# Cross-attention scores of two heads on two row tiles of TensorE, as pairs in two PSUM banks

## The chip, the core and the metric

One core of a Trainium2 chip. The metric is the device time of one execution in microseconds (us), as the median of several executions. TensorE (PE in the profile) runs matmuls and loads their stationary operand with separate weight loads (PEld); VectorE (DVE), ScalarE (ACT) and GpSimd (POOL) work on SBUF and PSUM; SyncE (SP) issues most DMAs. PSUM has eight banks of 512 float32 columns on 128 partitions.

## The reference, cut to what matters

A decoder layer on x of 8 batches x 256 tokens x 256 features: a self-attention with a radial kernel, a cross-attention with 16 heads of 16 features over a context of 256 tokens, and a top-2 mixture of 8 experts. Each part has a layer norm ahead and a residual behind. The change touches the scores of the cross-attention:

```python
q = (query @ Wq + bq).reshape(N, Lq, H, D)       # H = 16, D = 16
k = (keys @ Wk + bk).reshape(N, -1, H, D)
energy = jnp.einsum('nqhd,nkhd->nhqk', q, k)
energy = jnp.where(mask == 0, neg, energy)
attn = jax.nn.softmax(energy / sqrt(D), axis=-1)
out = jnp.einsum('nhqk,nkhd->nqhd', attn, v)
```

## The kernel before

The program is written engine by engine, with semaphores. `attention(core, name, eng, it)` is one iteration of a software pipeline over the 8 batches (iterations -1 to 9); each `at(lag, stage)` call runs a stage for the batch `it - lag`, and the order of these calls is the order of instructions on each engine. After it comes the expert part in tiles of 128 rows; its indices are made by small VectorE and TensorE steps (`routing_...`, `table_product`) that run inside iterations 8 and 9.

The scores are needed in float32 quality, so q and k are split into a high and a low half, and a head's 16 features become 3 x 16 = 48 rows of contraction (high-high, high-low, low-high). SyncE copies them with DMAs from `cq_hi`, `cq_lo`, `ck_hi`, `ck_lo` into `q_stack` and `k_stack` (L1108, L1111). In `k_stack` rows 0 to 47 hold head c = 0 of a pair i and rows 48 to 95 head c = 1. `q_stack` has a plane for each c in which the rows of the other head are zero, set once by GpSimd (L594), so that one product over 96 rows gives one head.

The scores are made twice. First with queries on the partitions, for the row maxima: `st_scores` (L1276, L1279), one tile n = 2i + c for each head, 16 per batch. A tile is one bank: a product of an identity with the bf16 mask (512 columns) writes it, two products of 256 columns add the scores, and VectorE takes the maxima (L1287). `st_maxima` turns the maxima, splits them, and two DMAs (L1315) put them as rows 96 and 97 under `q_stack`; `k_stack` has ones there. Then `st_exps` makes the scores again with keys on the partitions (L1333, L1336: mask and two products over 98 rows), and ScalarE takes the exponential (L1348) into `exp_ring`. Both use banks 3 to 6 in turn, so a tile waits for the reader of the tile four before it. `st_weighted` (L1365) multiplies four heads at a time with the values: 32 columns of weights for each head, on four column tiles of TensorE, in float32, which the trace shows as two matmul records for each product.

In the text S, E and W stand for tiles of `st_scores`, `st_exps` and groups of `st_weighted`. In an iteration from 2 to 6, TensorE runs, with L1023 the split products of all projections: `st_rbf`, S, output, E, transposes, E, `st_rbf_out`, E, W0, E, ck projection, E, transposes, W1, E, S, cq projection, transposes, S, W2, S, k projection, S, q and value projections, norms, W3, S, transposes, S, router, cross value, maxima, transposes, S.

Of the kernel before, what the change touches and what calls it, by code (L numbers as in the profile page):

```python
# [20 lines left out]
H = 16  # L36
# [14 lines left out]
QROWS = 2 * 3 * HD  # L51
# [252 lines left out]
def plan_even_stacks(core):  # L304

    sb = partial(buffer, core)
    core.q_stack, core.k_stack, core.v_aug = ([sb(f"{n}0", shape, dt), None] for n, shape, dt in (
        ("q_stack", [KT, H // KT, S], F32R), ("k_stack", [H // KT, S], F32R), ("v_aug", [KT, H, 32], F32)))
    core.hi["k"], core.lo["k"] = sb("k_hi", [KT, S], F32R), sb("k_lo", [KT, S], F32R)


def plan_odd_stacks(core):

    sb = partial(buffer, core)
    core.q_stack[1] = sb("q_stack1", [KT, H // KT, S], F32R)
# [131 lines left out]
def make_events(core):  # L447
# [5 lines left out]
    for n in ("const_pool const_vec weights_split masks_ready neg_mask prior_pool stacks_zero "  # L453
# [4 lines left out]
    core.m["stacked"] = dma("m_stacked", 2)  # L458
# [7 lines left out]
        s_tile=16, t_tile=16, av=4,  # L466
# [3 lines left out]
        cv=2, maxed=16, m_hi=1, m_lo=1, exp=16, av_out=2, r_heads=2, headsN=2, hT_hi=1, hT_lo=1,  # L470
# [114 lines left out]
def setup_stacks(core, e):  # L585
    E = core.E
    for p in range(2):
        for r in range(2):
            row = QROWS + r
            e.dma_start(core.k_stack[p][row:row + 1, :, :].bitcast(F32),  # L590
                        core.one_rows[0:1, :].bitcast(F32).rearrange("a (o s) -> a o s", o=1)
                        .to_broadcast([1, H // KT, S])).then_inc(E["prior_pool"], 16)
    for p in range(2):
        e.memset(core.q_stack[p][:, :, :, :].bitcast(F32), 0.0).then_inc(E["stacks_zero"], 1)  # L594
# [38 lines left out]
def setup_over(core, e):  # L633
    E = core.E
    e.wait_ge(E["prior_pool"], 64)
# [89 lines left out]
def attention(core, name, eng, it):  # L725
# [49 lines left out]
    scores(1, 3)  # L775
    at(3, st_output)
    exps(2, 0, 1)
    if ahead:
        scores(1, 4, 5)
# [11 lines left out]
    exps(2, 2, 3, 4)  # L791
    if ahead:
        scores(1, 6, 7)
    at(0, st_rbf_out)
    if ahead:
        scores(1, 8)
    if name == "gpsimd" and 3 <= it.v < 7:
        split_first(core, eng, 2 * (it.v - 3))
    exps(2, 5, 6)
# [5 lines left out]
    exps(2, 7)  # L805
# [3 lines left out]
    exps(2, 8, 9)  # L809
    if ahead:  # L810
        scores(1, 9, 10)
    at(0, st_normalise, 1)
    exps(2, 10)
# [5 lines left out]
    exps(2, 11)  # L819
    if ahead:  # L820
        scores(1, 11)
# [3 lines left out]
    if ahead:  # L825
        scores(1, 12, 13)
    at(2, st_weighted, 1)
    exps(2, 12)
# [3 lines left out]
    exps(2, 13, 14, 15)  # L832
# [14 lines left out]
    if not ahead:  # L847
        scores(1, 4, 5)
    at(0, st_project, "cq")
    at(-1, st_transpose, "xnT")  # L850
    if not ahead:
        scores(1, 6)
    at(2, st_weighted, 2)
    if not ahead:
        scores(1, 7, 8, 9)
    at(-1, st_project, "k")
    if not ahead:
        scores(1, 10, 11)
# [5 lines left out]
    if not ahead:  # L864
        scores(1, 12, 13)
    at(3, st_router_transpose)
    at(2, st_heads_transposed)
    scores(1, 14, 15)
# [17 lines left out]
    scores(0, 0, 1, 2)  # L886
# [142 lines left out]
def st_project(core, name, eng, b, it, which):  # L1029
# [64 lines left out]
    elif name == "sync" and which in ("ck", "cq"):  # L1094
# [4 lines left out]
        if which == "cq" and isinstance(b.v, int) and b.v < 2:  # L1099
            eng.wait_ge(core.E["stacks_zero"], b.v + 1)  # L1100
        parts = (hi, hi, lo) if which == "cq" else (hi, lo, hi)
        for r in (0, 1, 2) if which == "cq" else (0, 2, 1):
            if parts[r] is lo:
                split.wait(eng, b, apart=core.apart)
            for c in range(KT):
                rows = slice((3 * c + r) * HD, (3 * c + r + 1) * HD)
                if which == "cq":
                    core.q_stacked.at(eng.dma_start(core.q_stack[b.p][rows, c, :, :].bitcast(F32),  # L1108
# [152 lines left out]
def st_scores(core, name, eng, b, it, n):  # L1261
    q_stack, k_stack = core.q_stack[b.p], core.k_stack[b.p]
    i, c = n // 2, n % 2
    ps = core.psum[3 + n % 4]
    if name == "tensor":
        if n == 0:
# [15 lines left out]
    elif name == "vector":  # L1282
        if n == 0:
# [911 lines left out]
```

## Time and profile before

| | |
|---|---|
| median of 3 runs | 636.39 us (635.74 to 636.68) |
| span of the profiled execution | 635.7 us |
| TensorE matmuls busy | 587.5 us, 92% |
| VectorE, ScalarE, GpSimd busy | 367.9, 333.5, 225.7 us |
| mean granted TensorE clock | 0.966 of 2.4 GHz |

The profiled execution's span lies 0.7 us under the median of the runs. The attention pipeline runs from the start to about 355 us, the experts from there to the end. Line numbers (L1276) are those of the listing above. Matmuls overlap in their records: a record begins when TensorE takes the instruction and ends when its last result is modelled to arrive, so the distance from start to start gives the cost of one in a stream, and the duration its latency.

### The profile page before, as it was taken

What the parts mean: (1) busy time and instruction counts of PE and PEld (TensorE: products, weight loads), DVE (VectorE), ACT (ScalarE), POOL (GpSimd) and SP (SyncE); (2) the same over time, 40 slices, a digit from 0 to 9 for tenths busy, and PEclk for the clock granted to TensorE, in tenths of its full rate; (3) what the DMA queues carried; (4) which work ended last, traced back from release to release, by engine and by line L of the source; (5) the groups of instructions that cost most, each with busy time, mean ns of one, the idle gap of its engine ahead of it and who ended that gap; (6) DMA issues with size and microseconds to landing.
All of it is one profiled execution on the core that took longest, in us unless ns stands there. A gap on an engine that the chain in (4) does not pass through costs nothing.

```text
span 635.7 us, 15168 instructions
## 1 busy us (share of the span) xinstructions
PE 587.5 (92%) x4851; PEld 540.2 (85%) x4852; DVE 367.9 (58%) x920; ACT 333.5 (52%) x787; POOL 225.7 (35%) x283
## 2 busy tenths in 40 slices
PE   4878799999999999998978799999999999999992
PEld 3767788889798888877666799999999999999992
DVE  3638567768676776858778877574232332323321
ACT  4432365555637455552454774555656556565560
POOL 8512212211312221110103815533554555545532
PEclk9859899999999999999979899999999999999997
DMA  7392909154290916427069855666676676766741
GB/s 224 101 107 78 116 4 101 20 74 80 32 121 1 116 38 74 79 37 104 30 196 312 291 191 168 179 180 214 178 211 201 178 225 174 212 201 181 222 96 23
DMA packets 55430, 85.34 MB, mean 134 GB/s; under 512 B 6416, under 2 KB 44144, under 8 KB 55376
## 3 DMA queue, kind: packets, MB, share of 16 engines
q1 hardware_dynamic: 46368, 73.59, 47.9%
q0 software_dynamic: 7616, 10.26, 8.5%
q10 hardware_dynamic: 1392, 0.79, 0.4%
q8 instruction: 32, 0.52, 0.4%
q14 instruction: 22, 0.18, 0.1%
HBM read 62.44 MB, written 9.31 MB: 113 GB/s over the span
## 4 chain that ended last, share of the span: by engine, by line
PE 79%; DVE 7%; DMA 5%; ACT 3%; issue 3%; SPq 2%; POOL 1%; POOLq 0%; ACTq 0%; DVEq 0%
PE bank L2096 21%; PE bank L2136 17%; PE bank L1023 15%; PE bank L1365 4%; PE bank L1333 4%; PE bank L1336 4%; PE bank L1276 4%; PE bank L1279 4%; PE bank L989 2%; PE bank L2060 1%; DVE row_max L1287 1%; DMA exp_ring<-L_attn_Wo 1%; DMA q_stack<-cq_lo 1%; DMA slots_in<-xn_rows,gather_now 1%; DMA experts_w<-L_ffn_W 1%
## 5 line engine op out<-in xcount | busy, mean ns | idle before, releaser
L2096 PE MATMUL bank<-slots_t,w_now 128*128 128x128 f32 x1248 | 145.7, 275 | 0.0
L2096 PEld LDWEIGHTS bank<-slots_t,w_now 128*128 128x128 f32 x1248 | 142.4, 192 | 0.0
L2106 ACT ACTIVATE hid<-bank,b_tile 128x128 f32<-128x128 f32 x312 | 88.9, 367 | 53.2 <-PE bank L2096 48.7
L2116 DVE TENSOR_TENSOR hid_lo<-hid,hid_hi 128x1024 fp32r<-128x1024 f32 x39 | 47.8, 1226 | 107.3 <-ACT hid_hi L2113 101.1
L2049 POOL DMA_INDIRECT out<-y,scatter_now x39 | 65.0, 1666 | 111.9 <-DMA out<-y,scatter_now 76.9
L1287 DVE TENSOR_REDUCE row_max<-bank 128x2 f32<-128x512 f32 x128 | 81.1, 681 | 6.7 <-PE bank L1279 5.9
L2136 PE MATMUL bank<-experts_w,hid_hi 128*128 x624 | 83.1, 285 | 0.0
L1348 ACT ACTIVATE exp_ring<-bank 128x512 f32<-128x512 f32 x128 | 67.5, 606 | 24.9 <-PE bank L1336 24.9
L2136 PEld LDWEIGHTS bank<-experts_w,hid_hi 128*128 128x128 f32 x624 | 76.3, 188 | 0.0
L1279 PE MATMUL bank<-k_stack,q_stack 96*128 96x256 f32 x256 | 67.4, 377 | 0.0
L1336 PE MATMUL bank<-q_stack,k_stack 98*128 98x256 f32 x256 | 66.1, 378 | 0.0
L1336 PEld LDWEIGHTS bank<-q_stack,k_stack 98*128 98x128 f32 x256 | 50.6, 198 | 3.4
L1279 PEld LDWEIGHTS bank<-k_stack,q_stack 96*128 96x128 f32 x256 | 50.2, 196 | 3.5
L922 POOL TENSOR_SCALAR rstd<-moments 128x2 f32<-128x2 f32 x24 | 8.3, 345 | 125.0 <-DVE moments L919 124.9
L2113 ACT ACTIVATE hid_hi<-hid 128x512 fp32r<-128x512 f32 x78 | 49.3, 633 | 4.7
L1276 PE MATMUL bank<-mask_q,ident_bf 128*128 128x512 bf16 x128 | 49.8, 389 | 2.0 <-DMA q_stack<-cq_lo 2.0
L2034 POOL DMA_INDIRECT slots_in<-xn_rows,gather_now x39 | 41.9, 1075 | 25.8 <-POOL gather_now L2031 15.1
L1333 PE MATMUL bank<-mask_k,ident_bf 128*128 128x512 bf16 x128 | 50.2, 392 | 0.0
L2031 POOL COPY gather_now<-gather_idx 128x1 uint32 x39 | 42.6, 1092 | 10.0 <-DVE jump L1883 10.0
L2136 PE MATMUL bank<-experts_w,hid_lo 128*128 x312 | 43.1, 280 | 0.0
L2066 ACT ACTIVATE slots_t<-bank 128x256 f32<-128x256 f32 x39 | 15.0, 384 | 53.0 <-PE bank L2060 53.0
L2136 PEld LDWEIGHTS bank<-experts_w,hid_lo 128*128 128x128 f32 x312 | 39.5, 188 | 0.0
(276 smaller groups left out, 1039.5 us busy)
## 6 DMA issues: line engine op xcount, KB each, us to landing
w_now<-L_ffn_W SPq DMA_DIRECT2D x39, 1024.0 KB
experts_w<-L_ffn_W SPq DMA_DIRECT2D x8, 1024.0 KB
k_stack<-ck_hi SPq DMA_DIRECT2D x32, 128.0 KB, 4.1
q_stack<-cq_hi SPq DMA_DIRECT2D x32, 128.0 KB, 6.6
ctx_in<-ctx SPq DMA_DIRECT2D x8, 256.0 KB, 8.3
k_stack<-ck_lo SPq DMA_DIRECT2D x16, 128.0 KB, 5.5
q_stack<-cq_lo SPq DMA_DIRECT2D x16, 128.0 KB, 7.6
out<-x SPq DMA_DIRECT2D x7, 256.0 KB, 7.1
```

What stands on the lines that cost most here:

```text
L1023: mm = eng.matmul(out, a, b, start=start and i == 0, stop=stop and i == len(terms) - 1, skip_group_check=skip)
L1276: eng.matmul(ps[:, :], core.ident_bf[:, :], core.mask_q[:, :, :], start=True, stop=False, skip_group_check=True)
L1279: mm = eng.matmul(ps[:, qt * S:(qt + 1) * S], q_stack[0:QROWS, c, i, qt * P:(qt + 1) * P], k_stack[0:QROWS, i, :], start=False, stop=True, ...
L1287: core.e["maxed"].at(eng.tensor_reduce(core.row_max[:, :, h], ps[:, :].rearrange("p (t k) -> p t k", t=KT), AX.X, ALU.max))
L1333: eng.matmul(ps[:, :], core.ident_bf[:, :], core.mask_k[:, :, :], start=True, stop=False, skip_group_check=True)
L1336: mm = eng.matmul(ps[:, kt * S:(kt + 1) * S], core.k_stack[b.p][0:rows, i, kt * P:(kt + 1) * P], core.q_stack[b.p][0:rows, c, i, :], start ...
L1348: core.e["exp"].at(eng.activation(core.exp_ring[:, n % 8, :, :], ps[:, :], ACT.Exp, scale=HD ** -0.5))
L2049: core.rows_out.at(eng.indirect_dma_start(core.out_rows, bass.IndirectOffsetOnAxis(ap=core.scatter_now[b.p][:, :], axis=0), core.y[b.p][:, ...
L2096: mm = eng.matmul(banks[half][:, f * P:(f + 1) * P], core.w1_now[b.p][:, c, start:start + P], core.slots_t[b.p][:, c, :], start=c == 0, st ...
L2106: act = eng.activation(core.hid[:, g, :], banks[half][:, f * P:(f + 1) * P], ACT.Relu, bias=core.b1_tile[b.p][:, g:g + 1])
L2113: core.m["hid_hi"].at(eng.activation(core.hid_hi[b.p][:, part, :], core.hid[:, part, :], ACT.Copy))
L2136: mm = eng.matmul(ps[:, 0:D], left[b.p][:, f, :], core.experts_w[:, bass.ds(x * PLACE + (part * FT * D + f * D), D)], start=term == 0 and ...
```

## The change

Two heads (c = 0 and 1 of a pair i) are computed together. `k_stack` and `q_stack` hold head c = 0 in rows 0 to 47 and head c = 1 in rows 64 to 111; `q_stack` loses its second plane and its zeros. Each product contracts over 48 rows (50 for the exponentials) on one half of the rows of TensorE's array; the products of c = 0 and c = 1 follow each other in the program and write two neighbouring banks ("pair" buffers of 1024 columns; there are two, in the place of banks 3 to 6). The mask stays a product with the full identity over 128 rows, one for each head, ahead of the four products. VectorE and ScalarE read 1024 columns with one instruction. The semaphores count pairs, a pair waits for the reader of the pair two before it, and the calls in `attention` are regrouped by pairs.

```diff
-QROWS = 2 * 3 * HD
+QROWS = 3 * HD
+HALF = P // 2
+PAIRS = H // KT
...
-    core.psum = [core.ctx.enter_context(nc.psum_tensor(f"bank{i}", [P, 512], F32)) for i in range(8)]
+    core.pair = [core.ctx.enter_context(nc.psum_tensor(f"pair{i}", [P, 2 * 512], F32)) for i in range(2)]
...
     for p in range(2):
-        for r in range(2):
-            row = QROWS + r
-            e.dma_start(core.k_stack[p][row:row + 1, :, :].bitcast(F32),
+        for c in range(KT):
+            for r in range(2):
+                row = c * HALF + QROWS + r
+                e.dma_start(core.k_stack[p][row:row + 1, :, :].bitcast(F32),
...
-    for p in range(2):
-        e.memset(core.q_stack[p][:, :, :, :].bitcast(F32), 0.0).then_inc(E["stacks_zero"], 1)
...
+def mask_product(core, eng, pair, mask):
+
+    for c in range(KT):
+        eng.matmul(pair[:, c * 512:(c + 1) * 512], core.ident_bf[:, :], mask[:, :, :], start=True, stop=False,
+                   skip_group_check=True)
...
-        if n < 4:
-            core.e["maxed"].wait(eng, b.back(1), 12 + n)
-        elif n < 8 and b.v > 0:
-            core.e["exp"].wait(eng, b.back(1), 8 + n)
+        if i < 2:
+            core.e["maxed"].wait(eng, b.back(1), PAIRS - 2 + i)
+        elif i < 4 and b.v > 0:
+            core.e["exp"].wait(eng, b.back(1), PAIRS - 4 + i)
         else:
-            core.e["maxed"].wait(eng, b, n - 4)
-        eng.matmul(ps[:, :], core.ident_bf[:, :], core.mask_q[:, :, :], start=True, stop=False,
-                   skip_group_check=True)
+            core.e["maxed"].wait(eng, b, i - 2)
+        mask_product(core, eng, pair, core.mask_q)
         for qt in range(KT):
-            mm = eng.matmul(ps[:, qt * S:(qt + 1) * S], q_stack[0:QROWS, c, i, qt * P:(qt + 1) * P],
-                            k_stack[0:QROWS, i, :], start=False, stop=True, skip_group_check=True)
+            for c in range(KT):
+                rows = slice(c * HALF, c * HALF + QROWS)
+                mm = eng.matmul(pair[:, c * 512 + qt * S:c * 512 + (qt + 1) * S],
+                                q_stack[rows, i, qt * P:(qt + 1) * P], k_stack[rows, i, :],
+                                start=False, stop=True, skip_group_check=True)
```

`st_exps` is changed in the same way: two mask products, then for each kt the product of c = 0 and that of c = 1 over 50 rows, a wait for the exponential of pair i - 2, and one activation for both heads. `st_maxima` issues four DMAs of half the size in the place of two. The calls in `attention` go over as follows (a number is a tile before and a pair after):

```diff
-    scores(1, 3)
+    scores(1, 1)
     at(3, st_output)
-    exps(2, 0, 1)
+    exps(2, 0)
     if ahead:
-        scores(1, 4, 5)
+        scores(1, 2)
     if it.v > 0:
         at(0, st_rbf_split)
...
-    exps(2, 2, 3, 4)
+    exps(2, 1)
...
-    exps(2, 5, 6)
+    exps(2, 2)
...
     at(2, st_weighted, 0)
-    exps(2, 7)
+    exps(2, 3)
...
-    exps(2, 8, 9)
+    exps(2, 4)
...
-    exps(2, 11)
+    exps(2, 5)
...
     at(2, st_weighted, 1)
-    exps(2, 12)
+    exps(2, 6)
...
-    exps(2, 13, 14, 15)
+    exps(2, 7)
...
     if not ahead:
-        scores(1, 4, 5)
+        scores(1, 2)
     at(0, st_project, "cq")
     at(-1, st_transpose, "xnT")
     if not ahead:
-        scores(1, 6)
+        scores(1, 3)
     at(2, st_weighted, 2)
...
-    scores(0, 0, 1, 2)
+    scores(0, 0)
```

## Rows read from the trace of the kernel before

**Rows 1.** The page's chain of work that ended last, shares of the span.

```profile
PE 79%; DVE 7%; DMA 5%; ACT 3%; issue 3%; SPq 2%; POOL 1%; POOLq 0%; ACTq 0%; DVEq 0%
```

**Rows 2.** Windows: us, busy us of PE, PEld, DVE, ACT, POOL (instructions), granted clock.

```profile
80.00:286.00 206.00, 205.65 (x1731) 176.16 (x1730) 148.30 (x361) 115.72 (x238) 45.72 (x66) 1.00 0.44 60
154.00:191.00 37.00, 37.00 (x315) 31.98 (x315) 27.61 (x69) 20.16 (x42) 9.02 (x13) 1.00 0.48 66
```

**Rows 3.** Timeline of TensorE: start us, us, engine, line, operation, count.

```profile
151.52 0.38 PE L1276 MATMUL bank<-mask_q,ident_bf 128*128 128x512 bf16 x1
151.98 0.39 PE L1276 MATMUL bank<-mask_q,ident_bf 128*128 128x512 bf16 x1
154.29 0.39 PE L1178 MATMUL bank<-norm_hi,neg_half 128*128 128x512 f32 x1
154.52 0.40 PE L1178 MATMUL bank<-norm_lo,neg_half 128*128 128x512 f32 x1
```

**Rows 4.** Timeline of TensorE around one group of the weighted sum (L1365).

```profile
161.71 0.28 PE L1336 MATMUL bank<-q_stack,k_stack 98*128 98x256 f32 x1
161.92 0.42 PE L1365 MATMUL bank<-exp_ring,v_aug 128*32 128x256 f32 x4
162.16 0.40 PE L1365 MATMUL bank<-exp_ring,v_aug 128*32 128x256 f32 x4
...
162.59 0.40 PE L1365 MATMUL bank<-exp_ring,v_aug 128*32 128x256 f32 x4
162.92 0.39 PE L1333 MATMUL bank<-mask_k,ident_bf 128*128 128x512 bf16 x1
```

**Rows 5.** Timeline of TensorE around the one transpose over 64 rows (L1599).

```profile
342.90 0.49 PE L1590 MATMUL bank<-tile_vals,row_hot 128*128 128x240 f32 x3
343.12 0.27 PE L1590 MATMUL bank<-tile_vals,row_hot 128*128 128x240 f32 x1
343.32 0.27 PE L1599 MATMUL bank<-ident,b_rows 64*128 64x64 f32 x1
343.52 0.41 PE L1365 MATMUL bank<-exp_ring,v_aug 128*32 128x256 f32 x2
345.39 0.33 PE L1442 MATMUL bank<-ident,xn_ffn 128*128 128x128 f32 x1
345.55 0.38 PE L1442 MATMUL bank<-ident,xn_ffn 128*128 128x128 f32 x2
```

**Rows 6.** Groups of instructions by line and shape: busy us, mean ns of one.

```profile
L1336 PEld LDWEIGHTS bank<-q_stack,k_stack 98*128 98x128 f32 x256 | 50.6, 198 | 3.4
L1365 PEld LDWEIGHTS bank<-exp_ring,v_aug 128*32 128x32 f32 x512 | 13.5, 109 | 9.3 <-issue 1.0
L1442 PEld LDWEIGHTS bank<-ident,xn_ffn 128*128 128x128 f32 x32 | 3.6, 140 | 0.7 <-issue 0.7
L1537 ACT ACTIVATE experts_w<-experts_w 128x2048 fp32r<-128x2048 f32 x8 | 15.2, 1904 | 5.1 <-DMA experts_w<-L_ffn_W 5.1
L1348 ACT ACTIVATE exp_ring<-bank 128x512 f32<-128x512 f32 x128 | 67.5, 606 | 24.9 <-PE bank L1336 24.9
```

**Rows 7.** Timeline of VectorE, iteration 1 and the start of iteration 8.

```profile
54.90 1.89 DVE L1287 TENSOR_REDUCE row_max<-bank 128x2 f32<-128x512 f32 x3 [0.29 <-PE bank L1279]
297.24 1.89 DVE L1287 TENSOR_REDUCE row_max<-bank 128x2 f32<-128x512 f32 x3 [1.37 <-PE bank L1279]
```

**Rows 8.** The chain that ended last, in order of time, iterations 7 to 9.

```profile
289.43 7.04 DMA q_stack<-cq_lo
304.40 0.42 PE bank L1580 x2
316.34 1.04 PE bank L1365 x16
317.40 5.69 DMA experts_w<-L_ffn_W
```

**Rows 9.** Source view of the DMAs of the maxima: issue ns min/median/max.

```profile
L1315 SPq DMA_DIRECT2D q_stack<-max_lo x8: 575/590/880, 81.0 to 325.9; - x8
```

More of the change, by code:

```diff
@@ L189, in run @@
     nc, t = core.nc, core.t
-    core.psum = [core.ctx.enter_context(nc.psum_tensor(f"bank{i}", [P, 512], F32)) for i in range(8)]
+    banks = {i: core.ctx.enter_context(nc.psum_tensor(f"bank{i}", [P, 512], F32)) for i in range(3)}
+    core.pair = [core.ctx.enter_context(nc.psum_tensor(f"pair{i}", [P, 2 * 512], F32)) for i in range(2)]
+    banks[7] = core.ctx.enter_context(nc.psum_tensor("bank7", [P, 512], F32))
+    for i, pair in enumerate(core.pair):
+        for c in range(2):
+            banks[3 + 2 * i + c] = pair[:, c * 512:(c + 1) * 512]
+    core.psum = [banks[i] for i in range(8)]
     top = nc.sbuf_usable_end
@@ L864, in attention @@
     if not ahead:
-        scores(1, 12, 13)
+        scores(1, 6)
     at(3, st_router_transpose)
     at(2, st_heads_transposed)
-    scores(1, 14, 15)
+    scores(1, 7)
     at(3, st_router)
@@ L1281, in st_scores @@
         core.e["s_tile"].at(mm)
     elif name == "vector":
-        if n == 0:
+        if i == 0:
             core.e["p_max"].wait(eng, b.back(1))
-        core.e["s_tile"].wait(eng, b, n)
-        h = c * (H // KT) + i
-        core.e["maxed"].at(eng.tensor_reduce(core.row_max[:, :, h], ps[:, :].rearrange("p (t k) -> p t k", t=KT),
+        core.e["s_tile"].wait(eng, b, i)
+        maxima = core.row_max[:, :, :].rearrange("p t (c i) -> p c t i", c=KT)[:, :, :, i]
+        core.e["maxed"].at(eng.tensor_reduce(maxima, pair[:, :].rearrange("p (c t k) -> p c t k", c=KT, t=KT),
@@ L1313, in st_maxima, with st_exps @@
                 core.e["m_lo"].wait(eng, b)
-            row = QROWS + r
-            core.m["stacked"].at(eng.dma_start(core.q_stack[b.p][row:row + 1, :, :, :].bitcast(F32),
-                                               part[0:H, :].bitcast(F32)), b)
-def st_exps(core, name, eng, b, it, n):
-    rows = QROWS + 2
-    i, c = n // 2, n % 2
-    ps = core.psum[3 + n % 4]
+            for c in range(KT):
+                row = c * HALF + QROWS + r
+                core.m["stacked"].at(eng.dma_start(core.q_stack[b.p][row:row + 1, :, :].bitcast(F32),
+                                                   part[c * PAIRS:(c + 1) * PAIRS, :].bitcast(F32)), b)
+def st_exps(core, name, eng, b, it, i):
+    pair = core.pair[i % 2]
     if name == "tensor":
-        if n == 0:
+        if i == 0:
             core.m["stacked"].wait(eng, b)
-        if n >= 4:
-            core.e["exp"].wait(eng, b, n - 4)
+        if i >= 2:
+            core.e["exp"].wait(eng, b, i - 2)
         elif b.back(-1).inside(NB):
-            core.e["maxed"].wait(eng, b.back(-1), n)
+            core.e["maxed"].wait(eng, b.back(-1), i)
         else:
-            core.e["maxed"].wait(eng, b, 12 + n)
-        eng.matmul(ps[:, :], core.ident_bf[:, :], core.mask_k[:, :, :], start=True, stop=False,
-                   skip_group_check=True)
+            core.e["maxed"].wait(eng, b, PAIRS - 2 + i)
+        mask_product(core, eng, pair, core.mask_k)
         for kt in range(KT):
-            mm = eng.matmul(ps[:, kt * S:(kt + 1) * S], core.k_stack[b.p][0:rows, i, kt * P:(kt + 1) * P],
-                            core.q_stack[b.p][0:rows, c, i, :], start=False, stop=True, skip_group_check=True)
+            for c in range(KT):
+                rows = slice(c * HALF, c * HALF + QROWS + 2)
+                mm = eng.matmul(pair[:, c * 512 + kt * S:c * 512 + (kt + 1) * S],
+                                core.k_stack[b.p][rows, i, kt * P:(kt + 1) * P], core.q_stack[b.p][rows, i, :],
+                                start=False, stop=True, skip_group_check=True)
         core.e["t_tile"].at(mm)
     elif name == "scalar":
-        core.e["t_tile"].wait(eng, b, n)
-        if n % 4 == 0:
-            g = n // 4
+        core.e["t_tile"].wait(eng, b, i)
+        if i % 2 == 0:
+            g = i // 2
             if g >= 2:
```

52 lines of the change are left out of this document (24 added, 28 removed).

## The prediction

> **What bounds the kernel now.** I read the page's chain of waits first: most of it is TensorE [rows 1]. Then windows over the attention part. From about 80 us to 286 us TensorE's records leave next to no gap (205.65 of 206 us) at the full granted clock, while VectorE and ScalarE are busy 148 and 116 us [rows 2]; in one iteration they are 28 and 20 of 37 us. So in iterations 2 to 7 every nanosecond that TensorE needs more or less moves the end, and time saved on VectorE or ScalarE moves nothing. One such iteration lasts 36.9 us (5.6 of them in this stretch), and 16 pairs of heads pass in it, 8 for the maxima and 8 for the exponentials. Before 80 us VectorE paces, from 286 to 355 us a chain of DMAs, routing steps and some TensorE, and from 355 us on the experts, which the change does not touch.
>
> **The unit cost before.** A mask product and its two products take 0.47 us from mask to mask (151.98 - 151.52 and the next ones [rows 3]), so a pair of heads costs 0.94 us. In it a 512-column product accounts for some 0.23 us (two of them follow each other at 0.23 [rows 3]) and each 256-column product for 0.12. The array streams 1024 columns for each head, 0.427 us at 2.4 GHz, so little but streaming is in it: all weight loads are hidden behind the product ahead of them.
>
> **What the change gains.** The masks are the same two products. The four products of a pair become two steps, if the two row tiles really work at once. The nearest row for that is the weighted sum, where four column tiles work at once: four records start together, and the next four follow after 0.215 us, the time that one tile needs [rows 4]. Taking that for row tiles too, two steps of 0.117 us replace four: 0.234 us saved for each pair, 0.94 - 0.234 = 0.706 us. The two mask products follow each other with no product between them, 0.231 + 0.225 us, which with the two steps gives 0.69.
>
> **What the change adds.** TensorE now goes from the full array to two row tiles and back in every pair. The trace prices such a trip. The last full product at 161.71 would be followed at 161.83; the first product of the weighted sum comes at 161.92, 0.09 later. Its first step takes 0.24 and not 0.215: 0.025 us more, a weight load that nothing hides, because it is not issued before the array has emptied. The last step starts at 162.59 and the next full product at 162.92: 0.33, of which the step is 0.215 and the stagger of four tiles 0.02, so 0.095 to leave [rows 4]. That this holds for row tiles as well, and not for column tiles alone, shows at the one instruction over 64 rows: L1599 follows its forerunner by 0.20 us, where the three L1590 ahead of it stand 0.11 apart (342.90 to 343.12 in two steps), and L1365 follows it by 0.20 again [rows 5]. So entering and leaving cost 0.09 + 0.10 with no work in them.
>
> The Trainium skill says the same (TensorEngine Tiling (Array Packing), Key Properties: changing the tiling mode, not just the tile, drains TensorE). It gives no price; without that rule the pair would be the 0.69 us above.
>
> Then the exposed load. The weights of a head are 128 columns of float32r, and the first two loads of a pair can't hide behind the masks. I price it by two rows: after a trip, a load that is recorded with 109 ns costs 25 ns (above), one recorded with 140 ns costs 56: L1442 to L1442 takes 0.165 (345.39 to 345.55) where its steady distance is 0.109 [rows 5, 6]. Both are the recorded time less 84. The loads of the scores are recorded with 192 in most cases (mean 198 [rows 6]), so about 108 ns. Its bounds are 25 ns, if what counts is how long a column tile's load took, and 0.43 us, if the four loads of a pair run one after the other. I take 108 and let both loads of a step run at once, as the four of the weighted sum do.
>
> The sum for a pair: masks 0.456 + 0.09 + 0.108 + two steps 0.234 + 0.007 stagger + 0.095 = **0.99 us against 0.94, +0.047 us** (the fraction before rounding is 0.987). The saving is eaten by the trip.
>
> **On the path.** 5.6 iterations of 16 pairs between 80 and 286 us, and 9 pairs between 304.4 and 316.3 us where the chain is TensorE again [rows 8]: 99 pairs x 0.047 = **+4.7 us**. The other 29 of the 128 pairs lie behind VectorE's work (iteration 1) or behind the DMAs at 289 and 317 us [rows 8], whose waits absorb 0.05 us each.
>
> Where a pair stands right ahead of a weighted group, TensorE goes from row tiles to column tiles directly, one change instead of two. That is so at W0 (behind E2) and W2 (behind S3) in each iteration, and at W2 and W3 in iteration 8: 13 times 0.1 = **-1.3 us**.
>
> **Coarser buffers.** ScalarE's instruction over 1024 columns: 0.606 us for 512 columns, 1.904 for 2048 of another line, so (1904 - 606) / 1536 = 0.85 ns for a further column and 1.04 us for 1024 [rows 6]. Before, TensorE could run four tiles ahead; now it can run two pairs ahead. E6, E7 and S2 stand in a row after W1, and S2 needs the buffer of E6: ScalarE starts 0.1 us into E7, ends at 1.14, and E7 is over at 0.99, so S2 waits about 0.2 us with handing over, once in each of 6 iterations, and in iteration 8 at S2 and at E5 (E3, E4, E5 in a row there): 8 x 0.2 = **+1.6 us**. Everywhere else at least one projection, transpose or weighted group stands between, and the wait is over. Behind S2 the cq projection is queued, and behind that everything, so nothing gives it back.
>
> **Iterations 8 and 9.** Before, 17 tiles lay between the product at 304.40, which waits for VectorE, and W3 at 316.34; now it is 9 pairs, or 18 tiles, because the tile 6 moves behind that wait: +0.5. VectorE's first reduce at 297.24 [rows 7] waits for a pair and not a tile, which costs 0.4 and is partly won back by fewer instructions: +0.3. Together **+0.8 us**. In iteration 9 TensorE's table products (L1590) wait for VectorE's steps, and with them the pairs that stand between; I cost them at nothing. If that cover were gone, 8 pairs would add 0.4 us.
>
> **Iteration 1.** VectorE is the pacer. It had three reduces in 1.89 us and then p_lo at 56.71 [rows 7]; now pair 1 and pair 2 stand ahead of p_lo, 2.4 us (0.68 + 0.54 for 1024 columns, twice), but rbf starts 0.4 us earlier, as only S0 is ahead of it. About +0.5 there, won back by the five later reduces. I take 0, with 1 us either way.
>
> **At nothing.** The memset that is gone and four more DMAs on GpSimd: its next work there waits for ScalarE's squares. The four DMAs of the maxima instead of two: 1.2 us more on SP [rows 9], with rbf, S1 and the output products between them and E0, and only a DMA of the next batch's ck queued behind, 15 us later. The stacks' DMAs move the same bytes.
>
> **Sum.** 4.7 - 1.3 + 1.6 + 0.8 = +5.8 us. On the profiled span 635.7 that is 641.5; on the median of the runs, 0.7 higher, **642.2 us**.
>
> **Rivals.** (A) The weight loads of row tiles cost only the 25 ns of the column tiles: pair 0.905, 99 x -0.035 = -3.5, waits of some 0.3 us, -1.3, +0.8: 634.5 us. For it: the load of 64 rows is recorded with less than a full one. Against: L1442's 56 ns.
>
> (B) The other side: the trip is not paid, because TensorE takes loads and products of row tiles while the full array's product still runs. Pair 0.69: 99 x -0.25 = -25, but ScalarE now holds TensorE up (E6 to S2 0.5 us, E3 to E4 too), some +5: 616 us. It decides if a trip costs under 0.25 us; against it speak the two distances of 0.20 us at L1599 [rows 5].
>
> (C) The two row tiles do not work at once, or their four loads queue: the change doesn't do what it says. Steps of 0.117 four times, pair 1.2 us: 99 x 0.24 = +24, no ScalarE waits, -0.5: 660 us. Against it: column tiles do work at once [rows 4]; no row shows it for row tiles.
>
> The Trainium skill (TensorE: Matmul & The Clock Gate, Measured speedup vs the span model) gives 3.07 times for four row tiles of 512 columns, which speaks for tiles at once; no trace here shows it. By that rule (C) falls away.
>
> **How the numbers follow.** My forecast 0.65, (A) 0.13, (B) 0.08, (C) 0.12, something else 0.02. The prediction is the likeliest case, 642.2, whose own range is 638 to 647 (0.03 us for the pair either way, 1 us in iteration 1, 0.1 us for each wait). Leaving out (B) and (C) leaves 633 to 650. A change within 0.2% (635.1 to 637.7) is no change by the spread of the runs: it lies between (A) and the forecast, 0.1. Slower by more: 0.6 of the forecast and (C), 0.72. Faster: (B) and most of (A), 0.18.
>
> **What would show it.** In the timeline of an iteration the masks of a pair stand 0.23 us apart, the first product over 48 rows 0.3 us after the second mask, c = 1 some 7 ns after c = 0, the next two 0.12 later after a first step of 0.22, and the next full product 0.2 us after the last; from pair to pair 0.99 us. If c = 1 starts 0.11 us after c = 0, it is (C); if the first product follows the mask by 0.23, it is (B). An iteration should last 37.7 us, the clock stay at 1.00, ScalarE be waited for ahead of S2. I'd be wrong by most if leaving row tiles were dearer or cheaper than leaving column tiles.

## The result and the profile after

Four executions of each kernel on one chip gave 648.48 us (644.91 to 651.0) after the change and 636.07 us (635.24 to 636.68) before it, a ratio of 1.0195 (95% interval 1.0152 to 1.0238). That is slower by 12.4 us, where 5.8 were forecast, and above the stated range of 638 to 647. Six further executions (e1 below) gave 645.51 us and 1.0144 (1.0103 to 1.0185), 9.5 us more, which lies inside the range. Ratios leave out an execution that is over 1.5% above the fastest of its kernel; that is one, 651.42 us in e4. The profiled execution of the changed kernel has a span of 649.0 us, 13.3 above that of before.

The chain of work that ended last, by engine, is made as before [rows 1], and the windows of [rows 2] now look so:

```profile
PE 75%; DVE 7%; DMA 6%; issue 3%; ACT 3%; SPq 2%; POOL 1%; POOLq 0%; DVEq 0%; ACTq 0%
```

```profile
80.00:286.00 206.00, 200.88 (x1625) 138.76 (x1651) 140.94 (x307) 109.67 (x183) 45.64 (x66) 1.00 0.42 57
159.00:196.00 37.00, 36.25 (x300) 25.42 (x303) 25.81 (x55) 18.79 (x32) 8.77 (x12) 1.00 0.48 65
```

TensorE is busy for 200.88 of 206 us and not 205.65, at the same full clock. Most of that difference is no idle time: some matmul records are missing from this profile (a pair at 172.24 has one mask record in place of two, and the gap ahead of it is put down to "issue"). In e1's profile of the same kernel an iteration has all its records, and the same stage looks so:

```profile
76.00:282.00 206.00, 203.81 (x1653) 138.42 (x1651) 141.00 (x306) 109.58 (x182) 45.62 (x66) 1.00 0.42 57
```

Its 2.2 us of gaps are waits for other engines and one DMA. So the emptied array doesn't show as idle time at all, because the records of matmuls overlap; it has to be read from the distances between starts. PEld fell from 176 to 139 us, above all because the loads of the two row tiles run side by side (their records start 3 or 4 ns apart); each is recorded with 183 to 187 ns, where the full ones had 190 to 202.

One pair, and the projection behind it, in the timeline of TensorE (start, duration, engine, line, operation, count). L1251 is the mask, L1273 the product of the maxima's scores, L1012 the split products that were L1023:

```profile
157.35 0.39 PE L1165 MATMUL bank<-norm_lo,neg_half 128*128 128x512 f32 x1
157.59 0.60 PE L1251 MATMUL pair<-mask_q,ident_bf 128*128 128x512 bf16 x2
158.12 0.50 PE L1273 MATMUL pair<-k_stack,q_stack 48*128 48x256 f32 x4
158.56 0.50 PE L1012 MATMUL bank<-xattnWoh,tr_hi 128*128 128x256 f32 x2
158.90 0.40 PE L1012 MATMUL bank<-xattnWol,tr_hi 128*128 128x256 f32 x2
159.13 0.40 PE L1012 MATMUL bank<-xattnWoh,tr_lo 128*128 128x256 f32 x2
```

Narrower windows part the merged rows:

```profile
157.81 0.38 PE L1251 MATMUL pair<-mask_q,ident_bf 128*128 128x512 bf16 x1
158.12 0.39 PE L1273 MATMUL pair<-k_stack,q_stack 48*128 48x256 f32 x2
158.34 0.28 PE L1273 MATMUL pair<-k_stack,q_stack 48*128 48x256 f32 x2
```

The second mask 0.23 us after the first, then 0.31 to the first products, of which two start together; the second step 0.22 later; the full product 0.21 after that. From 157.59 to 158.56 it is 0.97 us, the pair of the forecast (0.99). But read on: the two L1012 at 158.56 take 0.34 us to the next, and the two behind them 0.24. The same place before the change:

```profile
154.80 0.59 PE L1279 MATMUL bank<-k_stack,q_stack 96*128 96x256 f32 x2
155.22 0.41 PE L1023 MATMUL bank<-xattnWoh,tr_hi 128*128 128x256 f32 x2
155.47 0.40 PE L1023 MATMUL bank<-xattnWol,tr_hi 128*128 128x256 f32 x2
```

There they took 0.25. The first full product behind a trip has its weight load exposed too, and pays 0.1 us after the pair has ended by the forecast's count.

The iteration, by the first weighted product W0 in two iterations that follow each other (before it was 161.92 to 198.84, 36.92 us):

```profile
165.03 1.07 PE L1363 MATMUL bank<-exp_ring,v_aug 128*32 128x256 f32 x16
...
203.47 0.42 PE L1363 MATMUL bank<-exp_ring,v_aug 128*32 128x256 f32 x4
```

It lasts 38.44 us, +1.52, where +0.8 was forecast. Summed from start to start over an iteration of e1's profile, which has the same 38.44 us and all records, the stretches from a pair's first mask to whatever follows its products grew from 15.19 to 15.67 us (0.22 of it the wait ahead of S2), and what follows grew by 1.03: projections 12.64 to 13.41, transposes +0.11, router transposes +0.05, gate +0.10.

The instructions over 1024 columns, from the groups by line of this iteration (count, busy us, mean ns, idle before), and the wait of S2, from the timeline:

```profile
L1282 DVE TENSOR_REDUCE row_max<-pair 128x4 f32<-128x1024 f32 x8 | 9.7, 1220 | 0.8 <-PE pair L1273 0.8
L1345 ACT ACTIVATE exp_ring<-pair 128x1024 f32<-128x1024 f32 x8 | 8.1, 1025 | 4.1 <-PE pair L1331 4.0
L1273 PEld LDWEIGHTS pair<-k_stack,q_stack 48*128 48x128 f32 x32 | 2.4, 185 | 3.4 <-issue 3.4
```

```profile
174.18 0.61 PE L1251 MATMUL pair<-mask_q,ident_bf 128*128 128x512 bf16 x2 [0.15 <-ACT exp_ring L1345]
```

1.22 and 1.03 us, and one wait for ScalarE ahead of S2 in each iteration, as forecast. The gap in the records is 0.15 us; from start to start S2's mask comes 0.43 us after E7's second step, where 0.21 is usual, so the wait costs 0.22.

From W0 to W0 and by the landmarks around them, the two profiled executions differ by: nothing from the start to W0 of iteration 2 (88.80 and 88.72); 7.75 us in iterations 2 to 6; 1.2 in iteration 7 (32.3 to 33.5); 2.1 from W0 to W3 of iteration 8 (11.29 to 13.36); 0.6 from there to the first product of the experts; 1.7 in the experts, which the change does not touch. The last points to the clock, and the windows show a cold stretch, that is one at the lower of the clock's two levels: around the start of iteration 8 it lasts 3.4 us of the 7 shown. TensorE had waited 1.36 us for a DMA at 304.9 and 1.52 us for VectorE just before. In e1 it waited 1.12 and 1.51 us at the same places, and the clock stayed full, so these waits alone don't explain the fall. First the changed kernel's first profile, then the same stage in e1's:

```profile
311.00:318.00 7.00, 5.14 (x35) 2.44 (x36) 4.95 (x29) 2.16 (x3) 1.87 (x8) 0.76 0.13 41
```

```profile
305.00:312.00 7.00, 5.34 (x45) 2.54 (x44) 5.05 (x25) 3.23 (x4) 2.40 (x9) 1.00 0.23 75
```

35 matmuls pass in 7 us at 0.76, 45 at 1.00. Such stretches run at 1.2 in place of 2.4 GHz and come at different places in different executions. Over 56 executions of the kernel before, made beside the experiments, a mean clock higher by 0.01 goes with 2.8 us less (correlation -0.83). Where a difference of medians is set against the clock below, it is by this figure, which is an association and not a tested cause.

### The profile page after: what moved, and what is told of

It reads as the page before. It is cut to its first block, busy times and chain, and to the rows that moved or that the text cites. A ratio compares the mean times of both kernels' runs of the same rounds, so it can differ in the third digit from the quotient of the medians.

```text
span 649.0 us, 15019 instructions
## 1 busy us (share of the span) xinstructions
PE 592.9 (91%) x4814; PEld 494.8 (76%) x4852; DVE 365.0 (56%) x856; ACT 332.1 (51%) x723; POOL 216.9 (33%) x285
## 4 chain that ended last, share of the span: by engine, by line
PE 75%; DVE 7%; DMA 6%; issue 3%; ACT 3%; SPq 2%; POOL 1%; POOLq 0%; DVEq 0%; ACTq 0%
PE pair L2094 21%; PE bank L2134 16%; PE bank L1012 16%; PE pair L1251 6%; PE bank L1363 3%; PE pair L1331 3%; PE pair L1273 3%; PE bank L978 2%; DMA w_now<-L_ffn_W 1%; PE bank L2058 1%; ACT exp_ring L1345 1%; DMA exp_ring<-L_attn_Wo 1%; DMA q_stack<-cq_lo 1%; DMA slots_in<-xn_rows,gather_now 1%; DVE row_max L1282 1%
## 5 line engine op out<-in xcount | busy, mean ns | idle before, releaser
L2094 PE MATMUL pair<-slots_t,w_now 128*128 128x128 f32 x1248 | 147.5, 277 | 1.5 <-DMA w_now<-L_ffn_W 1.5
L2094 PEld LDWEIGHTS pair<-slots_t,w_now 128*128 128x128 f32 x1248 | 144.0, 194 | 1.8 <-DMA w_now<-L_ffn_W 1.8
L2104 ACT ACTIVATE hid<-pair,b_tile 128x128 f32<-128x128 f32 x312 | 88.6, 367 | 55.6 <-PE pair L2094 54.2
L1282 DVE TENSOR_REDUCE row_max<-pair 128x4 f32<-128x1024 f32 x64 | 77.3, 1220 | 16.6 <-PE pair L1273 16.3
L1345 ACT ACTIVATE exp_ring<-pair 128x1024 f32<-128x1024 f32 x64 | 64.7, 1025 | 38.5 <-PE pair L1331 38.3
L2032 POOL DMA_INDIRECT slots_in<-xn_rows,gather_now x39 | 40.3, 1034 | 25.8 <-POOL gather_now L2029 15.4
L1331 PEld LDWEIGHTS pair<-q_stack,k_stack 50*128 50x128 f32 x256 | 19.1, 185 | 27.5 <-issue 27.5
L1273 PEld LDWEIGHTS pair<-k_stack,q_stack 48*128 48x128 f32 x256 | 19.1, 185 | 27.1 <-issue 27.1
L1251 PE MATMUL pair<-mask_k,ident_bf 128*128 128x512 bf16 x113 | 35.5, 385 | 3.0 <-issue 1.3
L1251 PE MATMUL pair<-mask_q,ident_bf 128*128 128x512 bf16 x106 | 33.6, 382 | 5.0 <-DMA q_stack<-cq_lo 1.4
L1363 PE MATMUL bank<-exp_ring,v_aug 128*32 128x256 f32 x512 | 34.9, 393 | 0.0
L1331 PE MATMUL pair<-q_stack,k_stack 50*128 50x256 f32 x256 | 32.2, 330 | 0.0
```

The lines of the kernel that those rows point to most:

```text
L1251: eng.matmul(pair[:, c * 512:(c + 1) * 512], core.ident_bf[:, :], mask[:, :, :], start=True, stop=False, skip_group_check=True)
L1282: core.e["maxed"].at(eng.tensor_reduce(maxima, pair[:, :].rearrange("p (c t k) -> p c t k", c=KT, t=KT), AX.X, ALU.max))
L1331: mm = eng.matmul(pair[:, c * 512 + kt * S:c * 512 + (kt + 1) * S], core.k_stack[b.p][rows, i, kt * P:(kt + 1) * P], core.q_stack[b.p][row ...
L1345: core.e["exp"].at(eng.activation(slots.rearrange("p c t q -> p (c t q)"), pair[:, :], ACT.Exp, scale=HD ** -0.5))
L1363: mm = eng.matmul(ps[32 * q:32 * q + 32, (g % 2) * S:(g % 2 + 1) * S], core.v_aug[b.p][:, kt, head, :], core.exp_ring[:, head % 8, kt, :], ...
L2094: mm = eng.matmul(banks[half][:, f * P:(f + 1) * P], core.w1_now[b.p][:, c, start:start + P], core.slots_t[b.p][:, c, :], start=c == 0, st ...
```

## The experiments

The iteration (W0 to W0) repeats within 0.1 us inside a trace from iteration 3 to 6 and holds no cold stretch there, so the theories are told apart by it first, and by the medians second.

**e1, the changed kernel again**, for a firm size.

> The changed kernel once more, as the measure for the other three. Its four runs lay at 644.9, 646.2, 650.8 and 651.0 us, the lower two with a mean granted clock of 0.977 and the upper two with 0.967. If cold stretches of TensorE's clock come and go by chance, the runs fall into the same two groups again; if they belong to one chip or one hour, all lie in one group. An iteration (weighted group to weighted group) is 38.4 us in every case.

Measured: 645.51 us (643.59 to 648.74), before 636.03, ratio 1.0144 (1.0103 to 1.0185); iteration 38.44 us. The six lie at clocks of 0.973 to 0.983 and not in the two groups of the first comparison. Its size, 12.4, is 9.5 here, at a median clock of 0.980 against 0.972 there.

**e2, the grouping without the row tiles.** Two products over 96 or 98 rows with zeros, in the new order and the new buffers:

```diff
-                rows = slice(c * HALF, c * HALF + QROWS)
                 mm = eng.matmul(pair[:, c * 512 + qt * S:c * 512 + (qt + 1) * S],
-                                q_stack[rows, i, qt * P:(qt + 1) * P], k_stack[rows, i, :],
+                                q_stack[0:QROWS, c, i, qt * P:(qt + 1) * P], k_stack[0:QROWS, i, :],
```

> Row tiles undone alone: the products go over all rows again (96 and 98, with the zero plane), while the pair buffers, the order by pairs, the waits and the 1024-column reads stay. Theory T (the trip to row tiles and back costs what the change loses, above all because the weight load of the next full product is no longer hidden): an iteration 37.15 us (36.92 and 0.23 of the wait ahead of S2), in all 638 to 640 us. Rival G (the coarser pairs, their waits and their order cost it): the time stays at that of the changed kernel, 645 to 651 us, an iteration 38.2 or more.

Measured: 641.53 us (637.43 to 643.16), ratio 1.0072 (1.0042 to 1.0102); iteration 36.95. So the row tiles cost 1.49 us in each iteration, and the grouping 0.03 there, but the grouping costs 5.5 us in the whole. From W0 of iteration 2 to W0 of iteration 7 the traces give 183.9 us before, 184.5 in e2 and 191.7 in e1: 7.2 us for the row tiles, where the medians of e1 and e2 differ by 4.0 only. Their median clocks, 0.980 and 0.971, fit 2.4 of the rest; 0.8 stays open. Iteration 7 has a good part of what the grouping costs. These are TensorE's waits from its W0 to W0 of iteration 8, first before, then e2 (who waits <- for what, us, times, longest):

```profile
PE bank L1276 <- DMA q_stack<-cq_lo: 2.0, 1, 2.0
PE bank L1580 <- DVE both L1641: 1.1, 1, 1.1
```

```profile
PE bank L1578 <- DVE both L1639: 1.7, 1, 1.7
PE pair L1253 <- DMA q_stack<-cq_lo: 1.5, 1, 1.5
PE pair L1253 <- ACT exp_ring L1345: 0.4, 2, 0.2
```

Iteration 7 takes 0.85 us more. The waits grew by 0.5 in sum; 0.5 us of it ran at the lower clock, which can cost 0.25. The stretch from W0 to W3 of iteration 8 takes 12.18 us in e1, whose clock is full there, against 11.29 before.

**e3, the masks last.** The four products of a pair begin the accumulation and the masks end it, so that what stands behind the trip is a bf16 product of 512 columns, and the next projection's load hides behind that:

```diff
-        mask_product(core, eng, pair, core.mask_q)
         for qt in range(KT):
...
-                                start=False, stop=True, skip_group_check=True)
+                                start=True, stop=False, skip_group_check=True)
+        mm = mask_product(core, eng, pair, core.mask_q)
```

> The four products over 48 or 50 rows go first and the two masks last, accumulated on them. The trips stay, but the weight load behind a trip is now that of a mask (bf16, recorded with 97 ns, exposed 0.01 to 0.03 us) and no more that of the next float32 product (0.105 us for the projections, 0.056 for transposes). Theory T: an iteration loses 1.03 us of exposed loads, gains 0.4 for the masks' own, 0.2 because W0 and W2 are no longer entered from row tiles, and loses 0.4 because four pairs are entered from column tiles: 38.44 - 0.83 = 37.6 us, in all 5 to 6 us under the changed kernel. If the exposed load of the next product is not what costs (rivals G, or a fixed cost of leaving row tiles): an iteration 38.4, the same time.

Measured: 642.51 us (639.42 to 645.6), ratio 1.0089 (1.0061 to 1.0117); iteration 37.37, 1.07 less than e1. Its timeline:

```profile
157.44 0.50 PE L1331 MATMUL pair<-q_stack,k_stack 50*128 50x256 f32 x4
157.87 0.60 PE L1251 MATMUL pair<-mask_k,ident_bf 128*128 128x512 bf16 x2
158.13 0.59 PE L1012 MATMUL bank<-v_hi,p_hi 128*128 128x258 f32 x2
158.56 0.40 PE L1012 MATMUL bank<-v_lo,p_hi 128*128 128x258 f32 x2
```

The projection's first record now begins right behind a mask's, as in the kernel before, and from the last mask to the third product it is 0.46 us (158.10 to 158.56), where a mask and its two products took 0.47 before. With the same instructions and the same trips the load behind the trip costs nothing any more, and the iteration is 1.07 us shorter. That shows the exposed loads to be the cause. That 1.07 and 1.03 agree so closely is in part luck, because the forecast for this edit was 0.83, with three smaller terms in it. The median is 3.0 us under e1's and not 5 to 6; the clock, 0.969 against 0.980, fits the shortfall.

**e4, two pairs share a trip** (E3 with E4, E6 with E7, masks of both ahead, products of both behind; S2 behind the cq projection):

```diff
-    exps(2, 3)
+    if name == "tensor":
+        at(2, st_exps, 3, 4)
```

> E3 with E4 and E6 with E7 share one trip each (the four masks, then the eight products), and S2 stands behind the cq projection, out of ScalarE's wait. Theory T: two trips of 0.09 + 0.108 + 0.095 + 0.025 = 0.32 us less for each iteration, the wait of 0.23 gone, about 0.15 more waiting ahead of E4: 38.44 - 0.7 = 37.7 us, in all some 4.5 us under the changed kernel. If the trips cost nothing by themselves (rival G): 38.2 (the wait alone).

Measured: 647.47 us (640.83 to 651.42), ratio 1.0144 (1.0089 to 1.0199); iteration 37.63, so -0.81 for two trips fewer and the wait of S2. With 0.13 for the wait of S2 (e8), a trip with its two exposed loads is worth 0.34 us. The median is above e1's and not 4.5 us under it as expected, at a median clock of 0.968 against 0.980; it says nothing against e1 at this spread.

**e5, trains of two pairs everywhere**, masks last:

```diff
-    exps(2, 4)
...
-    exps(2, 5)
+    at(2, st_exps, 4, 5)
```

> All pairs run two by two: the eight products of two pairs over 48 or 50 rows, then their four masks, one trip for two pairs, masks last; the calls are ordered anew so that some 2 us of other TensorE work lie between two such trains, and the cq projection stands before E6 and E7. Theory T: from the iteration with masks last (37.4 us), 8 trips of 0.29 us each (the price that the shared trips gave) less, 2.3 us, and some 0.6 us of new waits for ScalarE and VectorE, which read 2.1 to 2.4 us behind each train: 35.7 us against 36.92 of the kernel before. With 1 to 3 us lost in the iterations 1, 7 and 8, the whole takes 631 to 634 us. If trips were not what the changed kernel pays, an iteration would stay at 37.4 or more.

Measured: 657.99 us (653.3 to 659.55), ratio 1.0335 (1.0287 to 1.0384); iteration 39.1, a miss. A train of two pairs takes 1.55 us from its first product to what follows its masks, 1.64 with the 0.09 to enter, against 1.88 before. The rest is new waits, from the timeline:

```profile
172.67 1.07 PE L1342 MATMUL bank<-exp_ring,v_aug 128*32 128x256 f32 x16
174.85 0.47 PE L987 MATMUL bank<-tr_hi,xattnWqh 128*128 128x256 f32 x2 [1.12 <-DVE tr_lo L977]
...
178.47 1.07 PE L1342 MATMUL bank<-exp_ring,v_aug 128*32 128x256 f32 x16
181.01 0.47 PE L987 MATMUL bank<-tr_hi,attnWkh 128*128 128x256 f32 x2 [1.47 <-DVE tr_lo L977]
```

A projection needs its transposes split by ScalarE and then VectorE, and ScalarE takes the two exponentials of a train, 1.94 us, before it. Only a weighted group, 1.0 us, stood between.

**e6, a pair put into a wait** (in iteration 8, E3 ahead of the prefix product that waits for VectorE).

> The changed kernel, with E3 of iteration 8 moved ahead of the prefix product that waits for VectorE, on TensorE alone. The grouping by pairs moved work behind that wait: with it filled, the stretch from W0 to W3 of iteration 8 loses one pair (0.97 us) and the idle time ahead of the product is 0.9 us instead of 1.8. If the cold stretch of the clock that follows there in most profiles comes from that idle time, it goes too (0.5 to 1 us). In all 1 to 2 us under the changed kernel; iterations 2 to 6 stay at 38.44.

Measured: 646.79 us (642.26 to 649.8), ratio 1.0172 (1.0123 to 1.0221); W0 to W3 of iteration 8 took 10.98 us against 12.18 in e1. The stage gained 1.20, a little more than the 0.97 expected; the whole, expected 1 to 2 us under the changed kernel, is not, and the medians are too spread to show it. Neither profile has a cold stretch between W0 and W3, so the guess on the clock stays untested.

**e7, head by head.** The order of the four products is c = 0, 0, 1, 1:

```diff
-        for qt in range(KT):
-            for c in range(KT):
+        for c in range(KT):
+            for qt in range(KT):
```

> The order of the four products within a pair is c = 0 twice, then c = 1 twice, and not in turn. If the tiles work at once only where instructions of different tiles follow each other, the four take three steps of 0.117 us and not two: an iteration 38.44 + 16 x 0.117 = 40.3 us. If TensorE reorders them or the tiles gain nothing from being at once (rival C of the prediction), it stays at 38.4.

Measured, one execution: 651.84 us; iteration 38.58, only 0.14 more than e1, so it is the second of the two outcomes and not the 40.3. The timeline of an E pair:

```profile
166.20 0.38 PE L1251 MATMUL pair<-mask_k,ident_bf 128*128 128x512 bf16 x1
166.51 0.51 PE L1331 MATMUL pair<-q_stack,k_stack 50*128 50x256 f32 x4
166.95 0.61 PE L1251 MATMUL pair<-mask_k,ident_bf 128*128 128x512 bf16 x2
```

From the first product to the next mask it is 0.44 us, as in e1's order, and the second record starts 7 ns after the first. Four products are still two steps. That the tiles do work at once is in the first timeline above, where two products over 48 rows pass in the time of one.

**e8, S2 behind the cq projection**, alone:

> The changed kernel with S2 behind the cq projection, so that ScalarE's exponential of E6 is done when S2 needs its buffer. The wait of 0.23 us that the profile after shows ahead of S2 goes: an iteration 38.21 us instead of 38.44. If another wait takes its place (S3 stands 0.4 us behind S2 then), less.

Measured, one execution: 654.08 us at a mean clock of 0.960; iteration 38.31, -0.13. The wait of S2 is gone (forecast 0.2).

**e9 and e10, trains with cover, and their control on the full array.** The order of e5 with more work between transposes and projection; e10 has the same order with products over 96 and 98 rows. The lines are changes against e5:

```diff
-    at(0, st_transpose, "xcT")
     at(2, st_weighted, 1)
     at(-1, st_normalise, 0)
-    at(0, st_project, "cq")
+    at(0, st_transpose, "xcT")
     at(2, st_exps, 6, 7)
...
     at(-1, st_transpose, "xnT")
+    at(0, st_project, "cq")
     at(2, st_weighted, 2)
-    at(-1, st_project, "k")
     at(1, st_scores, 2, 3)
+    at(-1, st_project, "k")
```

> The trains of two pairs of e5 with another order of the stages, so that two microseconds of other TensorE work lie between each set of transposes and its projection: W1, the transposes of xc, E6 and E7, the transposes of xn, the cq projection, W2, S2 and S3, then k; W3 ahead of the norms. Iteration 1 keeps the order in which S2 to S5 come early. e5's iteration of 39.1 us held 2.97 us of waits of TensorE (1.12 ahead of cq, 1.47 ahead of k, 0.22 ahead of the heads, 0.16 ahead of xc); without them it is 36.1. If the price of a trip and the exposed loads are all that the row tiles cost, then sharing both between two pairs gives 36.1 to 36.8 us here (up to 0.6 of new waits for ScalarE between the trains), under the 36.92 of the kernel before, and the whole comes to 636 to 644 us, because iterations 1, 7 and 8 still pay for the coarser grouping. Rival: it is not the waits, but two pairs at once keep ScalarE and VectorE from their other work wherever they stand; then new waits of 2 us or more appear in other places and the iteration stays above 38 us.

> Control of e9: the same order, the same trains and masks last, but each product on the full array over 96 (98) rows with zeros for the other head, as in the kernel before. If the row tiles bring what is worked out (two pairs 1.55 us against 4 x 0.47 = 1.88, less an exposed load of about 0.1 behind the train), this control's iteration is about 8 x 0.2 = 1.7 us longer in TensorE's work than e9's, less what waits it hides: 36.9 to 37.8 us, and the whole is 4 to 10 us above e9. Rival: the order alone makes the gain and the row tiles bring nothing even in trains; then both have the same iteration within 0.2 us.

Measured: e9 647.36 us (645.86 to 650.59), ratio 1.0172 (1.0147 to 1.0197), iteration 36.43; e10 653.92 us (651.11 to 656.5), ratio 1.0271 (1.0242 to 1.03), iteration 37.97, a little above its range. The two waits of e5 are gone; one has come, because VectorE's reduces of S4 and S5 stand ahead of the copy that frees the bank of the router's transposes:

```profile
169.28 0.74 PE L1309 MATMUL pair<-q_stack,k_stack 50*128 50x256 f32 x8
169.96 1.04 PE L1226 MATMUL pair<-mask_k,ident_bf 128*128 128x512 bf16 x4
...
183.77 0.66 PE L1419 MATMUL bank<-ident,xn_ffn 128*128 128x128 f32 x4 [0.95 <-DVE v_lo L1095]
```

In trains the row tiles bring 1.53 us an iteration (37.97 - 36.43), 6.6 us in the whole. That is eight times 0.19 to 0.20: at one and the same place, counted from the end of the transposes ahead, a train takes 1.64 us in e9 and 1.83 in e10. The total stays above that of before all the same: to W0 of iteration 2 it takes 91.5 us and not 84.9 as in e1 (with 10.2 us of cold clock and not 6.8), iteration 7 35.2 and not 33.1. The whole missed its range by 3 us. For iteration 7 the trains are not the whole cause, because e10, in the same order, takes 32.9; the windows of iteration 7, first e9, then e10, differ in the clock:

```profile
272.74:307.97 35.23, 31.47 (x244) 19.67 (x243) 21.38 (x49) 13.74 (x20) 4.59 (x12) 0.89 0.50 76
283.44:316.36 32.92, 30.37 (x243) 21.92 (x243) 21.29 (x49) 12.98 (x19) 4.58 (x12) 1.00 0.51 73
```

TensorE waits there for VectorE (1.5 us), ScalarE (0.9) and a DMA (0.9) in e9, and for VectorE (1.5) and ScalarE (0.9) in e10.

**e11, trains where TensorE sets the pace.** Trains in iterations 2 to 6, single pairs with masks last elsewhere, and the value projection ahead of S4 and S5 (that part is a change against e9):

```diff
+TRAINS = range(2, 7)
...
+    if it.v not in TRAINS:
+        return attention_single(core, name, eng, it)
...
-    at(1, st_scores, 4, 5)
     at(-1, st_value)
+    at(1, st_scores, 4, 5)
     at(2, st_weighted, 3)
```

> Trains as in e9 in iterations 2 to 6 only, where TensorE sets the pace; iterations 0, 1, 7, 8 and 9 keep single pairs in the order of the changed kernel (masks last, as in e3). In the trains' order the value projection and its copies now stand ahead of S4 and S5, so that VectorE frees the bank before its two reduces; e9 waited 0.95 us for that. Expected: an iteration of 35.5 us (36.43 less 0.95; up to 36.0 if part of the wait comes back ahead of the heads), 1.4 us under the kernel before. Outside the steady iterations as e3 and e1 with few cold stretches: 85.5 us to W0 of iteration 2, 33 to iteration 7's end, 12.2 to W3 of iteration 8, 39.6 to the experts, 281 behind. With 5 x 35.5 = 178 that is 629 us of span and 630 to 636 as a median, at or a little under the kernel before (636.5). Rival: what e9 lost outside the steady iterations (it was 6 to 8 us over the sum of its steady part) does not come from the trains' order there but from the passage itself, clock or routing; then the total stays at 640 us or more in spite of the shorter iteration.

Measured: 634.14 us (631.22 to 640.23, 8 executions), before 635.87, ratio 0.997 (0.994 to 1.0). The W0 of two iterations that follow each other:

```profile
159.72 0.42 PE L1509 MATMUL bank<-exp_ring,v_aug 128*32 128x256 f32 x4
```

```profile
195.32 0.42 PE L1509 MATMUL bank<-exp_ring,v_aug 128*32 128x256 f32 x4
```

35.6 us, 1.3 under the kernel before. This version is faster than the changed kernel by some 11 us and than the one before by 1.7, at the edge of what the measurement can tell. It came inside its range of 630 to 636, and the rival's 640 did not. It is 13.2 us under e9. Iterations 2 to 6 give 3.5 of that, and the median clocks (0.974 and 0.960) fit some 4; the other 6 or so are the best sign here that trains cost time outside the steady iterations.

## Where the prediction was right, and the step that failed

**The trip: right.** Entering, the exposed load of 0.108, two steps with c = 0 and c = 1 at once, the stagger and leaving add up to 0.97 us in the timeline for a forecast of 0.99. Rivals (A), 0.905, (B), 0.69, and (C), 1.2, are excluded by the same rows. Prices read at column tiles held for row tiles. Two sums of the rivals don't come out as written: by its own terms (C)'s pair is 0.987 + 0.234 = 1.22, 0.28 and not 0.24 above the 0.94, which makes 664 us and not 660, and (A) comes to 634.5 only if its 0.3 us is meant for each of the eight waits. Neither bears on what was measured.

**The failed step: "so 0.095 to leave".** The sum for a pair ended where the next full product begins. The prediction had read off L1442 that a load behind a trip costs 56 ns and used it for the first product in the row tiles alone; the same load lies behind leaving. Left out were 0.1 us for a projection or gate behind a pair and 0.05 for a transpose, 1.03 us in each iteration (5.8 in 5.6 of them). It was hidden in e3, and 1.07 us came back. The place chosen to price leaving [rows 4] could not show it, because a bf16 mask stands behind that group, whose own load costs next to nothing; and most pairs stand alone between full products.

**Mis-sized downwards: +0.047 for a pair.** Over an iteration the stretches of the 16 pairs grew by 0.48 us, 0.22 of that being S2's wait: 0.016 a pair instead of 0.047, with the direct passages to W0 and W2 (counted apart at -0.2) in it. Together 0.26 against 0.55.

**Waits ahead of S2: right** (0.22 in the trace, 0.13 by e8, 0.2 forecast).

**Around the steady iterations: mis-sized in iteration 7, near in 8.** For iteration 8 the forecast has 0.4 of waits, 0.8 for the later pairs, 9 pairs at 0.047 and two direct passages at -0.1, 1.4 us in all; e1 shows 0.9 up to W3. In iteration 7 the grouping was counted with one wait of 0.2 and costs 0.81 (e1, full clock) to 0.85 (e2). TensorE's prefix product waits 1.5 to 1.7 us there for VectorE and not 1.1, and S pairs wait 0.3 to 0.4 for ScalarE, but the wait for the DMA is shorter (1.1 to 1.5 and not 2.0), so that the waits sum to 3.1 us before and in e1, and to 3.6 in e2. Where the 0.81 of e1 comes from is therefore not shown. By e2 the grouping costs 5.5 us in all: 0.6 from W0 of iteration 2 to W0 of iteration 7, most of it before W0 of iteration 3, 0.85 in iteration 7, up to 0.9 in iteration 8, and 1.3 that fits e2's lower median clock (0.971 against 0.976, at 2.8 us for 0.01). The other 1.9 us I could not put to a place; iteration 1 and the set-up, where the forecast had 0 with 1 us either way, can't be compared between traces whose cold stretches there differ by 10 us (23.9 us of cold clock before W0 of iteration 2 before the change, 13.6 in e2).

**Not in the forecast: the clock.** The first profile lost about 3 us in cold stretches in iteration 8 and in the experts. e1's median is 3 us lower at a higher clock. At full clock in both traces the stages give 7.8 us for iterations 2 to 6, 0.8 for 7 and 0.9 for 8 up to W3; with 0.3 from there to the experts (39.1 to 39.4, where e1 has 6.8 us of cold clock and before 10.2) it is 9.8 in all, near e1's 9.5. The forecast of 5.8, with the 5.8 of the exposed loads added and 1.6 taken off for pairs that cost less than counted, would have been 10.0.

## What to carry to other kernels

Price a change of tiling mode over both its sides: 0.09 us to enter, 0.10 to leave, and on each side a weight load that nothing hides (0.11 for 128 float32r columns); put the cheapest load of the neighbourhood, here the bf16 mask, behind the trip. Row tiles halved the product time, and still lost, because a trip served only four products; eight for each trip won 1.53 us an iteration against the same order on the full array, once the order left ScalarE and VectorE the time to split the transposes. Where TensorE waits anyway the row tiles have little to give, and coarser groups cost time there (e2, and e9 against e11), so change the grouping only where TensorE is the bound.

## What the hardware showed unexpectedly

With the order c = 0, 0, 1, 1 (e7) the two tiles still work at once: the second record starts 7 ns after the first, and four products of 256 columns take 0.44 us up to the next mask. Kept in program order, c = 1 would start only with the second step of c = 0, and the three steps would take 0.55; one after another, the four would take 0.67. So the third product of the program seems to have gone ahead of the second, on the free tile. This is inferred from the time: the records name neither the tile nor the order in which the products reached TensorE, and 7 ns alone would not show it, because in the kernel before a product's record on the same array begins 28 to 40 ns behind a mask's. The Trainium skill (TensorE: Matmul & The Clock Gate, The mechanism) says that matmuls start in program order without reordering; e7's iteration, 38.58 us where strict order would have given the 40.3 expected, speaks against it across row tiles, in this one profile.

In e2, a pair of four full products with the two masks side by side costs 0.924 us (from its first mask to the next pair's) and not the 0.94 of alternating tiles. That is why its iteration (36.95) came out under the 37.15 expected, although S2 waits 0.35 us for ScalarE there and not the 0.23 put in: the stretches of all pairs sum to 15.21 us, against 15.19 before.
